# Reordering the first three slots of a routed attention kernel: separate waits for small inputs, weight splits moved between slots

### Which function is being tuned?

```python
# x: (64, 128, 512); itok: one of three mask kinds per sequence
attn_in = tanh(x @ W1 + b1); scores = attn_in @ v              # (b, s)
p = softmax(where(mask_of_kind, scores[:, None, :], -1e30))     # prefix / postfix / all but self
pooled = (p @ x) / count                                        # (b, j, 512)
# router: 8 experts per token
logits = norm(pooled) @ norm(sim) - sigmoid(gates)
mask = logits > 0, or the two best where none is
weights = softmax of relu(logits) over the mask
q, k, v = sum over chosen experts e of pooled @ wq[e], wk[e], wv[e]   # 128 wide each
attn_out = softmax(causal(q k^T / sqrt(128))) @ v
out = x + sum over chosen e of weights[e] * (attn_out @ wo[e])
```

### What does the change do?

The first load is that of x, and each small input has a semaphore of its own, waited for where it is read. The setup of VectorE and GpSimd is cut into functions placed inside the first slot (kinds, shares, column sums, router columns). The raw ring has four buffers in place of three. Experts 0 to 3 have their high halves made in the first slot, 0 to 2 their low halves too; before, it was experts 0 and 1. The rest follows in the second slot, in new places. The output weights are loaded in the second slot and split in the third, in four pieces on each engine; before, they were split at the end of the second slot.

```diff
-        WR = 3
+        WR = 4
@@ sync: loads
-            sp.dma_start(W1_raw[:], ...).then_inc(small_in, 16)
             sp.dma_start(x_sb[:, 0, :, :], ...).then_inc(x_in[0], 16)
-            sp.dma_start(sim_sb[:], ...).then_inc(small_in, 16)
-            ...
+            sp.dma_start(W1_raw[:], ...).then_inc(W1_in, 16)
+            sp.dma_start(b1_sb[:], ...).then_inc(b1_in, 16)
+            sp.dma_start(v_sb[:], ...).then_inc(v_in, 16)
+            sp.dma_start(itok_sb[:], ...).then_inc(itok_in, 16)
+            sp.dma_start(sim_sb[:], ...).then_inc(sim_in, 16)
+            sp.dma_start(sig[:], ...).then_inc(gates_in, 16)
...
-            for e in range(E):
-                sp.dma_start(wo_raw[:, e, :], wo[e, :, :]).then_inc(wo_in, 16)
...
+                if is_first(Q):
+                    for e in range(E):
+                        sp.dma_start(wo_raw[:, e, :], wo[e, :, :]).then_inc(wo_in, 16)
@@ scalar
-            act.wait_ge(small_in, 16 * SMALL_DMAS)
+            act.wait_ge(W1_in, 16)
             act.activation(W1_hi[:], ...)
-            act.activation(sig[:], sig[:], ACT.Exp, scale=-1.0).then_inc(gate_exp_ready, 1)
...
                 run(x_high, F)
                 run(copy_qk, A_)
-                weights_high(F, Q, 0, 4)
-                run(blocked_positions, F)
+                if is_first(Q):
+                    weight_high(4)
+                if F is not None and not is_first(F):
+                    blocked_positions(F)
                 run(take_first, Q, 0)
+                if is_first(Q):
+                    weight_high(5)
+                if is_first(F):
+                    act.wait_ge(b1_in, 16)
                 run(tanh, F)
+                if is_first(F):
+                    blocked_positions(F)
+                if is_first(Q):
+                    weight_high(6)
                 run(weighted_high, O, 0)
                 run(exp_attention, A_)
-                weights_high(F, Q, 4, 6)
                 run(exp_front, F)
+                if is_first(F):
+                    act.wait_ge(gates_in, 16)
+                    act.activation(sig[:], sig[:], ACT.Exp, scale=-1.0).then_inc(gate_exp_ready, 1)
+                    weight_high(0)
                 run(copy_p2, A_)
                 run(weighted_high, O, 1)
                 run(copy_p1, F)
-                weights_high(F, Q, 6, 8)
+                if is_first(F):
+                    weight_high(1)
+                if is_first(Q):
+                    weight_high(7)
                 run(copy_ao, A_)
-                for t in range(2):
-                    run(pooled_high, F, t)
+                run(pooled_high, F, 0)
+                out_weights_high(A_, 0)
+                run(pooled_high, F, 1)
+                out_weights_high(A_, 2)
+                if is_first(F):
+                    weight_high(2)
                 run(take_first, Q, 1)
-                out_weights_high(Q, 0, 8)
+                out_weights_high(A_, 4)
                 run(exp_router, F)
+                if is_first(F):
+                    weight_high(3)
+                out_weights_high(A_, 6)
@@ vector
-            dve.wait_ge(small_in, 16 * SMALL_DMAS)
...
                 run(x_low, F)
                 if is_first(F):
-                    router_columns()
+                    kinds_of_all()
+                    squares_of_columns()
+                if is_first(Q):
+                    weight_low(3)
                 run(weigh, O, 0, 0)
-                weights_low(F, Q, 0, 2)
                 run(take_expert, Q, 0, 1)
                 run(max_attention, A_)
+                if is_first(Q):
+                    weight_low(4)
                 run(weigh, O, 0, 1)
-                weights_low(F, Q, 2, 3)
                 run(take_expert, Q, 0, 2)
-                weights_low(F, Q, 3, 4)
+                if is_first(Q):
+                    weight_low(5)
                 run(take_expert, Q, 0, 3)
+                if is_first(F):
+                    shares_of_all()
                 run(max_front, F)
+                if is_first(F):
+                    weight_low(0)
+                    sums_of_columns()
                 run(weigh, O, 1, 0)
                 run(attention_weights, A_)
-                weights_low(F, Q, 4, 5)
                 run(take_expert, Q, 0, 4)
+                if is_first(Q):
+                    weight_low(6)
                 run(weighted_low, O, 0)
-                weights_low(F, Q, 5, 6)
                 run(take_expert, Q, 0, 5)
                 run(weigh, O, 1, 1)
-                weights_low(F, Q, 6, 7)
                 run(take_expert, Q, 0, 6)
-                weights_low(F, Q, 7, 8)
+                if is_first(Q):
+                    weight_low(7)
                 run(take_expert, Q, 0, 7)
                 run(weighted_low, O, 1)
                 run(pooled_low, F, 0)
                 run(pooled_low, F, 1)
+                if is_first(F):
+                    router_columns()
+                    weight_low(1)
                 run(take_expert, Q, 1, 1)
-                out_weights_low(Q, 0, 4)
+                out_weights_low(A_, 0)
                 route(Router.take_products, Router.join_parts, Router.shares)
                 ...
+                out_weights_low(A_, 2)
                 route(Router.logits, Router.differences, Router.comparisons, Router.gates)
                 ...
+                out_weights_low(A_, 4)
                 route(Router.sum_weights, Router.inverse_weights)
                 run(take_expert, Q, 1, 6)
                 run(find_bits, F)
+                if is_first(F):
+                    weight_low(2)
                 run(add_x, O, 1)
                 run(take_expert, Q, 1, 7)
-                out_weights_low(Q, 4, 8)
+                out_weights_low(A_, 6)
@@ tensor
-            pe.wait_ge(consts_ready, 1)
-            ...
+            pe.wait_ge(ident_ready, 1)
...
                 run(scores, F)
+                if is_first(F):
+                    squares_of_columns()
```

More of the change, by code:

```diff
@@ L188, in routed_ffn_kernel @@
         ps_wide = pb("ps_wide", [P, HE, S])
-        small_in = sem("small_in")
+        W1_in = sem("W1_in")
+        sim_in = sem("sim_in")
+        b1_in = sem("b1_in")
+        v_in = sem("v_in")
+        itok_in = sem("itok_in")
+        gates_in = sem("gates_in")
         w_in = [sem(f"w_in{i}") for i in range(WR)]
         wo_in = sem("wo_in")
+        v_wide_ready = sem("v_wide_ready")
+        ident_ready = sem("ident_ready")
+        selectors_ready = sem("selectors_ready")
         consts_ready = sem("consts_ready")
@@ L270, in routed_ffn_kernel @@
         y_ready = sems("y_ready", 2)
-        SMALL_DMAS = 6
-        EARLY_WEIGHTS = 2
         def after(eng, semaphore, value):
@@ L303, in _ @@
         def _(sp):
-            sp.dma_start(W1_raw[:], W1.rearrange("(c p) a -> p c a", p=P)).then_inc(small_in, 16)
             sp.dma_start(x_sb[:, 0, :, :], x[0:2, :, :].rearrange("t s c -> s t c")).then_inc(x_in[0], 16)
[L306 to L310, removed]
+            sp.dma_start(W1_raw[:], W1.rearrange("(c p) a -> p c a", p=P)).then_inc(W1_in, 16)
+            sp.dma_start(b1_sb[:], b1.rearrange("(a o) -> a o", o=1)).then_inc(b1_in, 16)
+            sp.dma_start(v_sb[:], v.rearrange("(a o) -> a o", o=1)).then_inc(v_in, 16)
+            sp.dma_start(itok_sb[:], itok.rearrange("(o b) -> o b", o=1).broadcast_to([P, B])).then_inc(itok_in, 16)
+            sp.dma_start(sim_sb[:], sim.rearrange("(c p) e -> p c e", p=P)).then_inc(sim_in, 16)
+            sp.dma_start(sig[:], gates.rearrange("(o e) -> o e", o=1).broadcast_to([P, E])).then_inc(gates_in, 16)
             for e in range(E):
@@ L316, in _ @@
                       .then_inc(w_in[e % WR], 16)
-                if e == EARLY_WEIGHTS:
+                if e == 2:
                     sp.dma_start(x_sb[:, 1, :, :], x[2:4, :, :].rearrange("t s c -> s t c")).then_inc(x_in[1], 16)
-            for e in range(E):
-                sp.dma_start(wo_raw[:, e, :], wo[e, :, :]).then_inc(wo_in, 16)
             def slot(F, Q, A_, O):
@@ L349, in _ @@
             link(pool.memset(ident[:], 0.0))
-            link(pool.affine_select(out=ident[:], in_=ident[:], compare_op=ALU.not_equal, fill=1.0, base=0,
-                                    pattern=[[-1, P]], channel_multiplier=1))
+            pool.affine_select(out=ident[:], in_=ident[:], compare_op=ALU.not_equal, fill=1.0, base=0,
+                               pattern=[[-1, P]], channel_multiplier=1).then_inc(ident_ready, 1)
+            link(pool.memset(ones[:], 1.0))
+            link(pool.iota(dist_int[:], pattern=[[1, S]], base=0, channel_multiplier=-1))
+            link(pool.iota(j_int[:], pattern=[[0, 1]], base=0, channel_multiplier=1))
+            pool.wait_ge(ident_ready, 1)
+            link(pool.memset(zeros16[:], 0.0))
+            pool.memset(half[:], 0.5)
+            pool.memset(halves[:], 0.5).then_inc(consts_ready, 1)
             link(pool.tensor_copy(ident16[:], ident[:]))
```

(110 more changed lines are left out.)

### What did one profiled run look like?

How to read it: one execution, slowest core, us unless ns; L and a number is a source line. 1 busy time by engine, 2 the same in 40 slices (tenths; PEclk the granted TensorE clock), 3 DMA queues, 4 the chain that set the end, 5 groups by cost and what they waited for, 6 DMA issues and landing times.

```text
span 1336.0 us, 23958 instructions
## 1 busy us (share of the span) xinstructions
PE 1211.3 (91%) x8443; PEld 771.0 (58%) x8443; DVE 753.9 (56%) x2031; ACT 385.8 (29%) x943; POOL 111.9 (8%) x231
## 2 busy tenths in 40 slices
PE   3568999899999999989999999999999999989986
PEld 2335665555566655555656666566666666656653
DVE  4445565556556566565665566546554556565443
ACT  3222332223233223232333332213322223322111
POOL 3000000000000000000000000000000000000000
PEclk9768999998999999989999999999999999989998
DMA  5221011110011111110111111101111101110001
GB/s 159 85 97 34 1 49 48 49 44 29 32 39 47 47 47 47 47 39 20 44 47 47 39 47 47 47 14 41 39 47 47 43 12 47 39 47 31 32 17 48
DMA packets 42113, 59.51 MB, mean 45 GB/s; under 512 B 3680, under 2 KB 16480, under 8 KB 42080
## 3 DMA queue, kind: packets, MB, share of 16 engines
q1 hardware_dynamic: 42080, 59.05, 13.2%
HBM read 42.26 MB, written 16.78 MB: 44 GB/s over the span
## 4 chain that ended last, share of the span: by engine, by line
PE 83%; DVE 9%; issue 4%; ACT 2%; POOL 1%; DMA 0%; SPq 0%; DVEq 0%; POOLq 0%
PE ps_qkv L982 16%; PE ps_qkv L983 15%; PE ps_qkv L984 15%; PE ps_out L1047 8%; PE ps_wide L1047 7%; PE ps_tall L936 4%; PE ps_front L919 3%; DVE qkv L637 2%; PE ps_tall L908 2%; PE ps_wide L1027 2%; PE ps_attn L1014 1%; PE ps_attn L993 1%; DVE ao_e L702 1%; PE ps_attn L1000 1%; PE ps_front L947 1%
## 5 line engine op out<-in xcount | busy, mean ns | idle before, releaser
L637 DVE SCALAR_TENSOR_TENSOR qkv<-ps_qkv,mask_share,qkv 128x384 f32<-128x384 f32 x448 | 275.7, 615 | 352.3 <-PE ps_qkv L985 344.6
L982 PE MATMUL ps_qkv<-w_hi,pool_hl 128*128 128x384 f16 x1288 | 429.7, 334 | 39.4 <-DVE qkv L637 18.9
L983 PE MATMUL ps_qkv<-w_lo,pool_hl 128*128 128x384 f16 x1288 | 430.0, 334 | 0.0
L984 PE MATMUL ps_qkv<-w_hi,pool_hl 128*128 128x384 f16 x1288 | 429.8, 334 | 0.0
L982 PEld LDWEIGHTS ps_qkv<-w_hi,pool_hl 128*128 128x128 f16 x1288 | 127.9, 99 | 130.9 <-issue 59.6
L984 PEld LDWEIGHTS ps_qkv<-w_hi,pool_hl 128*128 128x128 f16 x1288 | 128.5, 100 | 88.6 <-issue 8.6
L983 PEld LDWEIGHTS ps_qkv<-w_lo,pool_hl 128*128 128x128 f16 x1288 | 128.1, 99 | 73.0 <-issue 6.6
L389 POOL TENSOR_TENSOR sq_half<-pool_sq 128x256 f32<-128x256 f32 x64 | 46.3, 724 | 836.8 <-ACT pool_sq L503 836.7
L507 ACT ACTIVATE ao_hi<-ao_e 128x1024 f16<-128x1024 f32 x64 | 67.6, 1057 | 154.3 <-DVE ao_e L702 154.3
L437 ACT ACTIVATE xT_hi<-ps_tall 128x512 f16<-128x512 f32 x64 | 35.0, 595 | 245.6 <-PE ps_tall L908 245.6
L985 PE MATMUL ps_qkv<-zeros 128*128 128x2 f16 x512 | 83.7, 169 | 22.1 <-DVE qkv L637 12.1
(11 more groups left out here) (171 smaller groups left out, 1655.8 us busy)
## 6 DMA issues: line engine op xcount, KB each, us to landing
x_sb<-in_x_dram SPq DMA_DIRECT2D x32, 512.0 KB, 3.6
xo_sb<-in_x_dram SPq DMA_DIRECT2D x32, 512.0 KB, 4.3
out_dram<-xo_sb SPq DMA_DIRECT2D x64, 256.0 KB, 2.0
w_raw<-in_L_ffn_q_proj_dram SPq DMA_DIRECT2D x8, 256.0 KB, 3.7
w_raw<-in_L_ffn_k_proj_dram SPq DMA_DIRECT2D x8, 256.0 KB, 4.2
w_raw<-in_L_ffn_v_proj_dram SPq DMA_DIRECT2D x8, 256.0 KB, 5.1
wo_raw<-in_L_ffn_o_proj_dram SPq DMA_DIRECT2D x8, 256.0 KB, 5.3
W_raw<-in_L_cond_W_dram SPq DMA_DIRECT2D x1, 256.0 KB, 2.8
```

The lines of the kernel that those rows point to most:

```text
L637: dve.scalar_tensor_tensor(out=qkv[:, Q.slot, t, :], in0=ps_qkv[i % 2][:, 0:D3], scalar=mask_share[:, Q.slot, t, e:e + 1], in1=qkv[:, Q.sl ...
L982: pe.matmul(psum[:, 0:D3], hi[:, c, :], w_hi[:, e, c, :], start=(c == 0), stop=False)
L983: pe.matmul(psum[:, 0:D3], hi[:, c, :], w_lo[:, e, c, :], start=False, stop=False)
L984: pe.matmul(psum[:, 0:D3], lo[:, c, :], w_hi[:, e, c, :], start=False, stop=(c == NC - 1))
```

### How fast was the old version?

| what | value |
|---|---|
| median of 3 runs | 1338.4 us (1337.01 to 1342.64) |
| the profiled execution: its time, its span | 1337.88 us, 1336.0 us |
| mean granted TensorE clock over the span | 0.964 |
| PE busy | 1211.3 us, 91% |
| VectorE (DVE) busy | 753.9 us, 56% |
| ScalarE (ACT) busy | 385.8 us, 29% |
| GpSimd (POOL) busy | 111.9 us, 8% |
| chain that ended last, by engine | PE 83%, DVE 9%, issue 4%, ACT 2%, POOL 1% |

### Faster or slower?

New time over old: 0.9744, so faster.

The changed kernel takes 1304.78 us (median; 1302.99 to 1310.64) against 1338.97 us for the kernel before in the same comparison: a ratio of 0.9744, 95% interval 0.9714 to 0.9774, so 34.2 us less. The profiled execution took 1304.14 us, with a span of 1302.4 us (before 1336.0) at a mean granted clock of 0.967 (before 0.964).

A forecast was written before the change was run, and what follows sets the result against it. It took PE work to set a later slot's cost, with the change acting in the first 103 us, whose end moves everything behind. Sum: 1338.4 - 7 - 19 + 2, about 1314 us, range 1304 to 1327.

The forecast's parts named there:

- 7 us from the first slot: First slot, 0 to 40 us: with x loaded first, the token count comes near 32 to 33 instead of 39.91, 7 us won.
- 19 from the second: Second slot, 40 to 103 us: fewer PE waits for weight splits make it 44 instead of 63 us, 19 us won.
- a charge of 2 for the third: Third slot: the output weights' eight split pieces now run there, between VectorE and ScalarE work with slack; 2 us lost.
- the two stalls at experts 6 and 7: Second slot: small PE stalls expected to remain at these experts, despite early splits and four raw buffers; no separate size.
- 44 us for the slot: Second slot: forecast length after the change, instead of 63 us, with small stalls and some low clock at its start remaining.
- forecast near 6: First slot: PE's transposes of x expected to start near 6 us instead of 15.26, as x alone is waited for.
- The price of the late router columns: First slot: router columns, now behind the pooled split and directly ahead of the router products, cost about 2 to 3 us.
- the weight splits in the way: First slot: two weight splits get in the way of copies and of the router, costing about 1 us.

### Why was the prediction right, and where its sum fell short?

It forecast 1314 us (1304 to 1327), faster; the kernel took 1304.78, inside the range by less than 1 us. It summed 7 us from the first slot, 19 from the second and a charge of 2 for the third, 24 in all; the traces show 10.4, 23.2 and a charge of 0.1. All three terms missed to the same side, so it was the width of the range that held the time, and the reason given for the largest term was wrong in part.

**The main cause is the order of VectorE's program in the second slot.** Before, VectorE made the low half of an expert's weights only behind its take of the expert ahead, the instruction that adds PE's product to the sum. So PE waited for each of experts 2 to 7, 17.2 us in all, and much of its work ran at the low clock. With this order alone put back into the changed kernel, its second slot grew from 39.8 to 58.3 us and the kernel from 1304.8 to 1323.8 us. With the order of the splits alone changed in the kernel before (on VectorE, and on ScalarE to match), its second slot shrank from 63.0 to 50.1 us and the kernel took 1327.55 in place of 1339.99 us. That slot gave 23.2 of the 33.6 us by which the profiled span fell; the shorter first slot gave the other 10.4.

**The failed step: the reason given for the second slot.** The prediction had it that "with experts 0 to 3 split before and four raw buffers, the split of an expert should mostly be ready when PE gets there". It read the wait for splits rightly, and the two stalls at experts 6 and 7 that it left came out (0.4 and 2.7 us; the low half of 7 still stands behind the take of 6), but it put the gain down to earlier splits and more room. With early splits and four buffers but the old order, PE still waited 13.3 us for five splits. Nor was expert 3 split whole before the slot: its low half was made at 33.05 us, in the second slot, and that of expert 2 at 30.19. Three buffers in place of four cost 1.2 us of the second slot and nothing that the time shows; experts 2 and 3 split in the second slot cost it 5.4 us; the output weights put back there 0.8. So the order is worth 12.9 us (done alone) to 18.5 us (undone alone) of the 23.2, the early splits up to about 5, the other two about 1 each. Of those 5.4 us, 3.4 are PE's longer wait at expert 6 alone: with two more high halves in ScalarE's slot, that of expert 6 came behind a copy that waits for PE. So here too the place in an engine's program has a part, which was not separated. The parts do not add up exactly: taken one by one, the last three make 7.4 of the 10.3 us that the order alone leaves; the other 2.9 were not taken apart.

The Trainium skill, "Perfetto Trace Analysis", "Optimization Strategy", reads repeating bubbles as a possible sign of too few buffers. The measurement here decides otherwise: of six bubbles of up to 3.8 us, five stood with four buffers and the old order, and the fourth buffer brought no gain in the time.

**The second slot's size, 19 forecast and 23.2 measured.** The slot has 120 q, k, v matmuls of 384 columns, and the timeline gives their starts. Gaps of 0.5 us and more sum to 31.9 us before and 13.4 after. Matmuls 0.25 to 0.5 us apart (mostly 0.32, the low clock of 1.2 GHz) are 55 before and 23 after, most others being 0.16 us apart (2.4 GHz). By this estimate 18.5 us came from waits and other work between groups and 32 x 0.16 = 5.1 us from the clock, 23.6 for the 23.2 measured. The granted clock rose from 0.74 to 0.84 as the waits went. In the forecast's own terms, PE's waits for low halves fell by 14.1 us and its busy time by 8.0 (40.62 to 32.60); by its 44 us for the slot it had let more of both stay. The Trainium skill, "TensorE: Matmul & The Clock Gate", "HAM oscillation — how this bites in real kernels", describes a kernel whose waits for data between groups of matmuls put the clock back to half. The trace agrees: with the old order put back into the changed kernel the clock was 0.76 and 65 of the 120 matmuls were slow.

**The first slot, 7 forecast and 10.4 measured.** PE's first transposes came 10.9 us earlier (4.32 us; forecast near 6). With all six small inputs waited for together again, they began 4.9 us later and the slot was 5.5 us longer. The price of the late router columns (forecast 2 to 3 us) and of the weight splits in the way (about 1) came out a little lower. From the mask add (`DVE s`) to the token count at the slot's end it grew from 14.4 to 17.2 us. Of these 2.8 us, 1.7 are the columns ahead of the router products: PE started these at 23.79 us, 1.7 us behind GpSimd's last sum of squares (22.09), which it had waited for before. 0.7 is the copy `p1T` behind a weight's high half, and the rest are PE's own pooled and router products.

The term that was missing is a gain ahead of this: before, the columns and two low halves kept VectorE until 25.58 us while the scores stood ready at 23.95. Here are the two low halves, the scores and the mask add of the kernel before:

```profile
22.16 3.42 DVE L604 SCALAR_TENSOR_TENSOR w_lo<-w_raw,w_hi 128x1536 f16<-128x1536 f32 x2
22.73 1.22 PE L924 MATMUL ps_front<-h_sb,v_wide 128*128 128x256 f32 x2 [1.27 <-ACT h_sb L463]
25.50 0.42 DVE L653 TENSOR_TENSOR s<-ps_front,block_pos 128x256 f32<-128x256 f32 x1
```

From the start of the transposes to the mask add the time fell from 10.24 to 7.94 us, about 1.5 of the 2.3 being this wait. The three parts give -10.9 - 2.3 + 2.8 = -10.4 us.

**The third slot, a charge of 2 forecast, 0.1 measured.** The slot already had half of VectorE's output-weight work in the kernel before (two pieces from 102.80 us, 2.35 us). So VectorE's busy time in it rose only from 19.1 to 20.3 us; ScalarE's rose from 9.0 to 12.9, and the slot did not grow. With these splits put back in the second slot the third took 34.2 us in place of 37.2, at a granted clock of 1.00 in place of 0.91; but the third slot before, with as much of that work, took 37.1 at the same 0.91. In the two slots where the clock fell, it fell behind a wait of PE for GpSimd's sum of squares, of 1.6 us in the changed kernel and 1.3 in the kernel before; where it stayed, that wait was 0.9 us. Whether the length of this wait decided it was not tried.

### What carries over to other kernels?

Where two engines hand work back and forth, read the program order of the one that is not the bottleneck: an engine at half load can hold the bottleneck at every step if it does the preparation of item e behind the collection of item e-1. Moving the preparation one or two items ahead in its program added no work here, and is worth trying ahead of deeper rings. Then read the program of the engine that feeds it: in the runs where the splits of experts 2 and 3 stood in the second slot, the longest wait that was left, 3.8 us, hung on ScalarE's place for one high half. A bubble on TensorE can be paid a second time in its clock, so sum waits and slow matmuls together.

### What did the runs show of the hardware?

The third slot, with the same 132 q, k, v matmuls, took 37.2 us with 18 of them at the low clock in the changed kernel, and 34.2 us with 2 of them there when the output weights were split one slot earlier. Sixteen matmuls at 0.16 us more each make 2.6 of the 3.0 us, an estimate. It is of the size of the part effects measured here, and a reason to read slots in the trace beside the whole time.

ScalarE's first table load (1.28 us) ran at 0.74 us in the kernels before and after, where one wait stands ahead of the first copy. With six waits there it ran only behind the last of them, at 9.03 us, directly ahead of the copy. In this run the waits at the head of the program held back the load as well as the copy behind it.
